# Edge attention of a graph network: running sums in static buffers, block numbers read by other engines

### Which function is being tuned?

```python
def _gat_layer(h, src, dst, Wl, bl, Wr, br, att, bias, g, b):
    xl = (h @ Wl + bl).reshape(N, H, HD)
    xr = (h @ Wr + br).reshape(N, H, HD)
    e = jax.nn.leaky_relu(xl[src] + xr[dst], NEG)
    score = jnp.einsum('ehd,hd->eh', e, att)
    m = jax.ops.segment_max(score, dst, num_segments=N)
    m = jnp.where(jnp.isfinite(m), m, 0.0)
    ex = jnp.exp(score - m[dst])
    den = jax.ops.segment_sum(ex, dst, num_segments=N)
    alpha = ex / (den[dst] + 1e-16)
    out = jax.ops.segment_sum(alpha[:, :, None] * xl[src], dst, num_segments=N)
    ...
```

### What was edited?

In edge attention the running sums stand in two static buffers, `acc[0]` and `acc[1]`, which DVE writes in turn and ACT copies into `c.acc` at the group's block after every group; `c.reset` gets a factor of 16 so that the scale becomes zero at the first group of a block. The bf16 parts of the target rows are stored once per layer to an HBM tensor, `targets`, and SP fetches those of the group's block (128 x 384 bf16) into a ring of 8 static buffers, `mine`. So DVE and PE no longer load block numbers, and ACT and SP do. In both edge passes POOL may refill a gather buffer once the product that reads it is done, instead of once the group's sum is done, and ACT hands over the next indices in an earlier stage of the pipeline.

```diff
@@ -980,12 +980,12 @@
                         sp.wait_ge(stored, 16)
 
 
-def gather_rows(g, table, rows, idxb, idx_ready, rows_in, agg_done, begun):
+def gather_rows(g, table, rows, idxb, idx_ready, rows_in, rows_used, begun):
 
     def gather(i, r):
         n = RING * i + r
         g.wait_ge(idx_ready, n + 1)
-        wait(g, agg_done, n - RING + 1)
+        wait(g, rows_used, n - RING + 1)
         g.sem_inc(begun, 1)
         for k in range(TG):
             g.indirect_dma_start(out=rows[r][:, k, :], out_offset=None, in_=table,
@@ -1339,7 +1339,7 @@
             with nc.Block() as block:
                 @block.gpsimd
                 def _(g):
-                    gather_rows(g, table, rows, idxb, idx_ready, rows_in, agg_done, begun)
+                    gather_rows(g, table, rows, idxb, idx_ready, rows_in, sum1, begun)
 
                 @block.sync
                 def _(sp):
@@ -1481,13 +1481,13 @@
                             act.wait_ge(biased, g + 1)
                             wait(act, agg_done, g - 1)
                             act.activation(g2[k][:, :, 0:D], u2[:, :, :], ACT.Gelu_apprx_tanh).then_inc(gelu2, 1)
-                            next_idx(act, c, idxb, idx_ready, rows_in, i, r)
                         if mid:
                             g, k = RING * mid[0] + mid[1], mid[1] % 2
                             act.wait_ge(sum1, g + 1)
                             wait(act, sum2, g - 1)
                             act.activation(g1[k][:, :], ps_1[k][:, :], ACT.Gelu_apprx_tanh, bias=b1c[:, 0:1]) \
                                 .then_inc(gelu1, 1)
+                            next_idx(act, c, idxb, idx_ready, rows_in, mid[0], mid[1])
                         if first:
                             i, r, _ = first
                             g = RING * i + r
@@ -1566,7 +1566,7 @@
                     step(ve.tensor_copy(apart[:, :], ps[:, 0:NG]))
                     step(ve.tensor_tensor(c.reset[:, 1:NG], apart[:, 1:NG], apart[:, 0:NG - 1], ALU.not_equal))
                     step(ve.memset(c.reset[:, 0:1], 1.0))
-                    step(ve.tensor_scalar(c.reset[:, :], c.reset[:, :], -BIG, None, ALU.mult))
+                    step(ve.tensor_scalar(c.reset[:, :], c.reset[:, :], -16 * BIG, None, ALU.mult))
 
                 @block.tensor
                 def _(pe):
@@ -1574,7 +1574,7 @@
                     pe.matmul(ps[:, 0:NG], c.ones[0:1, :], blk[:, :], start=True, stop=True).then_inc(told, 1)
 
 
-def gatv2_pass(nc, c, table, att, hots, hotts):
+def gatv2_pass(nc, c, table, att, hots, hotts, targets):
 
 
 
@@ -1599,6 +1599,8 @@
         p = [sb(f"p{k}", [P, CUT]) for k in range(2)]
         val = [sb(f"val{k}", [P, TG, HW, HEADS]) for k in range(2)]
         faded = sb("faded", [BN, HW, HEADS])
+        acc = [sb(f"acc{k}", [BN, HEADS * HW]) for k in range(2)]
+        mine = [sb(f"mine{r}", [BN, PARTS, D], BF16) for r in range(RING)]
         picked = sb("picked", [D, D])
         att1 = sb("att1", [D, HEADS])
         att4 = sb("att4", [D, HEADS])
@@ -1612,36 +1614,47 @@
...
             with nc.Block() as block:
                 @block.gpsimd
                 def _(g):
-                    gather_rows(g, table, rows, idxb, idx_ready, rows_in, agg_done, begun)
+                    gather_rows(g, table, rows, idxb, idx_ready, rows_in, val_ready, begun)
 
                 @block.sync
                 def _(sp):
-                    def load(i, r):
+                    def blocks(g, n):
+                        _, values = nc.values_load_multi_w_load_instructions(
+                            c.gblk[0:1, bass.ds(g, n)], engines=[sp.engine], min_val=0, max_val=NB - 1,
+                            skip_runtime_bounds_check_because="the sort counts the blocks that end before a group, NB - 1 at most")
+                        return values
+
+                    def load(i, r, b):
                         n = RING * i + r
                         at = bass.ds(n, 1)
                         wait(sp, agg_done, n - RING + 1)
                         sp.sem_inc(begun, 1)
                         sp.dma_start(hott[r][:, :], hotts[:, at, :].rearrange("p o f -> p (o f)")).then_inc(hots_in[r], 16)
+                        sp.dma_start(mine[r][:, :, :].rearrange("p m f -> p (m f)"),
+                                     targets[:, bass.ds(b, 1), :].rearrange("p o f -> p (o f)")).then_inc(hots_in[r], 16)
                         sp.dma_start(hot[r][:, :, :].rearrange("p q n -> p (q n)"), hots[:, at, :].rearrange("p o f -> p (o f)")) \
                             .then_inc(hots_in[r], 16)
+                    b = blocks(0, RING)
                     for r in range(RING):
-                        load(0, r)
+                        load(0, r, b[r])
                     with sp.Fori(1, NG // RING) as i:
+                        b = blocks(RING * i, RING)
                         for r in range(RING):
-                            load(i, r)
+                            load(i, r, b[r])
+                    b = blocks(NG - NG % RING, NG % RING)
                     for r in range(NG % RING):
-                        load(NG // RING, r)
+                        load(NG // RING, r, b[r])
 
                 @block.vector
                 def _(ve):
@@ -1651,7 +1664,7 @@
                     ve.tensor_reduce(att1[:, :], picked[:, :].rearrange("p (f h) -> p h f", h=HEADS), AX.X, ALU.add).then_inc(att_set, 1)
                     ve.wait_ge(att_set, 2)
                     ve.tensor_scalar(att4[:, :], att1[:, :], 0.8, None, ALU.mult).then_inc(att_cols, 1)
-                    for buf in (*sc, *parts):
+                    for buf in (*sc, *parts, *acc):
                         ins = ve.memset(buf[:, :], 0.0)
                     ins.then_inc(cut_set, 1)
                     ve.wait_ge(cut_set, 1)
@@ -1659,7 +1672,7 @@
                     def step(stages):
                         sums, weights, merge, maxima, score, _ = stages
                         if sums:
-                            i, r, b = sums
+                            i, r, _ = sums
                             g, k = RING * i + r, r % 2
                             ve.wait_ge(rows_in[r], (i + 1) * (16 * TG))
                             ve.wait_ge(p_ready, g + 1)
@@ -1669,8 +1682,7 @@
                                              p[k][:, 0:SC].rearrange("p (q h) -> p q h", q=TG).unsqueeze(2)
                                              .to_broadcast([P, TG, HW, HEADS]), ALU.mult).then_inc(val_ready, 1)
                             wait(ve, acc_done, g)
-                            ve.tensor_tensor(faded[:, :, :], c.acc[:, bass.ds(b, 1), 0:HEADS * HW]
-                                             .rearrange("p a (f h) -> p (a f) h", h=HEADS),
+                            ve.tensor_tensor(faded[:, :, :], acc[(r - 1) % 2][:, :].rearrange("p (f h) -> p f h", h=HEADS),
                                              p[k][:, SC:CUT].unsqueeze(1).to_broadcast([BN, HW, HEADS]), ALU.mult) \
                                 .then_inc(faded_ok, 1)
                         if weights:
@@ -1722,9 +1734,9 @@
                         if sums:
                             ve.wait_ge(agg_done, g + 1)
                             ve.wait_ge(faded_ok, g + 1)
-                            ve.tensor_tensor(c.acc[:, bass.ds(b, 1), 0:HEADS * HW],
-                                             faded[:, :, :].rearrange("p f h -> p (f h)").unsqueeze(1),
-                                             ps_acc[:, 0:HEADS * HW].unsqueeze(1), ALU.add).then_inc(acc_done, 1)
+                            wait(ve, kept, g - 1)
+                            ve.tensor_tensor(acc[r % 2][:, :], faded[:, :, :].rearrange("p f h -> p (f h)"),
+                                             ps_acc[:, 0:HEADS * HW], ALU.add).then_inc(acc_done, 1)
                         if maxima:
                             top(3)
                             ve.wait_ge(topped, HEADS * mg + HEADS)
@@ -1732,7 +1744,7 @@
                             ve.wait_ge(newtop, mg + 1)
                             wait(ve, p_ready, mg - 3)
                             ve.scalar_tensor_tensor(t[mr % 4][:, SC:CUT], last, reset, new, ALU.add, ALU.subtract).then_inc(drop_ready, 1)
-                    pipeline(nc, ve, c, 6, step)
+                    pipeline(nc, ve, None, 6, step)
 
                 @block.scalar
                 def _(act):
@@ -1777,9 +1789,13 @@
                             act.wait_ge(sum_e, eg + 1)
                             wait(act, sc_ready, eg - 1)
                             act.activation(bent[er % 2][:, :], ps_e[:, :], ACT.Relu).then_inc(bent_ready, 1)
+                            next_idx(act, c, idxb, idx_ready, rows_in, ei, er)
                         if sums:
-                            next_idx(act, c, idxb, idx_ready, rows_in, sums[0], sums[1])
-                    pipeline(nc, act, None, 6, step)
+                            i, r, b = sums
```

(23 more changed lines are left out.)

### Where does the old version spend its time?

One profiled execution on the slowest core, in us unless ns is written; L12 is line 12 of the kernel. 1 busy time (PEld: TensorE's weight loads), 2 busy tenths in 40 slices (PEclk: granted clock), 3 DMA queues, 4 the chain that ended last, 5 costly groups with the idle time before them and its releaser, 6 DMA issues. The chain is left out here.

```text
span 9367.5 us, 159033 instructions
## 1 busy us (share of the span) xinstructions
PE 5887.5 (63%) x47286; PEld 4910.6 (52%) x47287; DVE 5123.8 (55%) x12263; ACT 2770.6 (30%) x6099; POOL 3652.9 (39%) x3623
## 2 busy tenths in 40 slices
PE   2222215666678766888887177777773777777666
PEld 1111112655567664555555166666662666666566
DVE  7333432999668663333334466666665666666622
ACT  1000000488557552334334122222221222222211
POOL 2666650244000004555553354445442455554300
PEclk9999999888899887888888577777776777777788
DMA  4111122234324223444445133333351333333545
GB/s 155 43 44 42 43 75 92 74 124 139 113 99 158 103 81 99 114 115 118 117 114 71 35 89 86 87 87 88 88 81 47 88 87 88 89 87 88 68 177 183
DMA packets 662770, 884.50 MB, mean 94 GB/s; under 512 B 304426, under 2 KB 487255, under 8 KB 643669
## 3 DMA queue, kind: packets, MB, share of 16 engines
q1 hardware_dynamic: 553028, 674.48, 22.3%
q0 software_dynamic: 109568, 207.74, 11.7%
HBM read 648.77 MB, written 233.08 MB: 94 GB/s over the span
## 5 line engine op out<-in xcount | busy, mean ns | idle before, releaser
L991 POOL DMA_INDIRECT rows<-head_table,idxb x1760 | 1691.9, 961 | 1898.7 <-ACT idxb L1006 1243.2
L991 POOL DMA_INDIRECT rows<-source_table,idxb x880 | 844.7, 960 | 1808.4 <-ACT idxb L1011 1154.0
L1704 DVE TENSOR_REDUCE gtop<-ps_top 128x1 f32<-128x512 f32 x1760 | 1208.1, 687 | 356.9 <-remote 226.5
L1816 PE MATMUL ps_sc<-att,bent 128*128 128x4 f32 x3520 | 543.7, 278 | 672.7 <-ACT bent L1779 644.9
L362 POOL DMA_INDIRECT records<-recb,idxb x784 | 772.6, 985 | 462.2 <-issue 451.5
L1816 PEld LDWEIGHTS ps_sc<-att,bent 128*128 128x128 f32 x3520 | 506.3, 221 | 713.9 <-ACT bent L1779 684.2
L1837 PE MATMUL ps_acc<-val,hot 128*128 128x132 f32 x3520 | 745.6, 378 | 108.2 <-DVE val L1667 66.9
L1779 ACT ACTIVATE bent<-ps_e 128x512 f32<-128x512 f32 x440 | 262.8, 597 | 1672.9 <-PE ps_e L1854 1055.2
L1825 PE MATMUL ps_top<-srow,sel 128*128 128x128 bf16 x7040 | 706.0, 260 | 64.1 <-DVE gtop L1704 58.8
L1837 PEld LDWEIGHTS ps_acc<-val,hot 128*128 128x128 f32 x3520 | 661.0, 277 | 120.4 <-DVE val L1667 74.4
L1825 PEld LDWEIGHTS ps_top<-srow,sel 128*128 128x128 bf16 x7040 | 622.8, 126 | 92.0 <-DVE gtop L1704 61.8
(11 more groups left out here) (328 smaller groups left out, 12527.1 us busy)
## 6 DMA issues: line engine op xcount, KB each, us to landing
logs<-log_counts SPq DMA_DIRECT2D x75, 1600.0 KB
hot<-one_hots SPq DMA_DIRECT2D x440, 256.0 KB
wt<-edge_weights SPq DMA_DIRECT2D x50, 1600.0 KB
one_hots<-hot SPq DMA_DIRECT2D x220, 256.0 KB
hott<-one_hots_t SPq DMA_DIRECT2D x440, 128.0 KB
edge_weights<-both SPq DMA_DIRECT2D x125, 320.0 KB, 2.6
log_counts<-none SPq DMA_DIRECT2D x125, 320.0 KB, 2.2
records<-blank SPq DMA_DIRECT2D x16, 1870.0 KB
```

Of the source, the lines that this page charges most:

```text
L991: g.indirect_dma_start(out=rows[r][:, k, :], out_offset=None, in_=table, in_offset=bass.IndirectOffsetOnAxis(ap=idxb[r][:, k:k + 1], axis= ...
L1704: ve.tensor_reduce(gtop[:, h:h + 1], ps_top[h % TOPS][:, :], AX.X, ALU.max).then_inc(topped, 1)
L1816: ins = pe.matmul(ps_sc[:, q * HEADS:(q + 1) * HEADS], bent[sr % 2][:, q * P:(q + 1) * P], att4[:, :], start=True, stop=True)
```

### How long did it take before?

| what | value |
|---|---|
| time, median of 3 executions | 9348.6 us (9340.33 to 9364.49) |
| profiled execution | 9369.2 us, span 9367.5 us |
| mean granted TensorE clock | 0.843 of full speed |
| PE / PEld busy | 5887.5 us (63%) / 4910.6 us (52%) |
| DVE busy | 5123.8 us (55%) |
| ACT busy | 2770.6 us (30%) |
| POOL busy | 3652.9 us (39%) |
| first edge-attention layer, first gather to the division of its sums | 5320.4 to 7041.7 us |
| division of the second one's sums | 8876.7 us |
| DMA over the span | 94 GB/s on average, 183 GB/s in the busiest of 40 slices |

### Did it help?

New time over old: 1.0349, so slower.

The changed kernel takes 9685.6 us (median of 8 executions, 9659.7 to 9694.1) against 9356.6 us before, a ratio of 1.0349 (95% interval 1.0336 to 1.0362): 329 us slower. The forecast was 9,300 us, faster.

A forecast was written before the change was run, and what follows sets the result against it. No engine full; a ring of hand-overs between PE, ACT and DVE was taken to pace edge attention. Terms -140 - 110 + 175 + 27 = -48 us gave 9,300 us as likeliest, between 9,190 and 9,400.

The forecast's parts named there:

- the gathers released earlier: In edge attention, and expected likewise in the message pass: gathers released earlier run ahead, so the gain is nothing.
- a ring PE, ACT, DVE: Edge attention's hand-overs pacing a group, 7.8 us: PE sums at edges, ACT bends, PE scores, DVE takes maxima, back to PE.
- no wait for rows is worth anything: Edge attention, and expected in the message pass: SyncE's loads, the 98 KB fetch and earlier gathers run ahead, worth nothing.
- The saved register loads: Edge attention, VectorE: no block-number loads each turn of eight groups; about 2.7 us a turn saved, 140 us in all.
- ScalarE's new ones: Edge attention, ScalarE: register loads behind the bend, ahead of the score row, make its matmuls 3.3 us late, costing 175 us.
- TensorE's block addresses: Edge attention, TensorE: no weight block addresses computed before the sums at the edges; 0.25 us a group saved, 110 us.
- Storing the target rows: Writing the target rows, 2.46 MB a layer at 183 GB/s of the busiest slice, adds 27 us.
- The strongest way to the other side: Edge attention: matmuls wholly cover TensorE's address gaps, ScalarE's loads and copy delay every turn and some ordinary groups; near 9,400 us.

### Why was the prediction wrong?

**The main cause.** The prediction said that the gathers released earlier run ahead and are worth nothing; it priced them at zero. They are the whole loss. A gather buffer used to be refilled when PE's group sum was done, and now when DVE's product is done; the indices used to be handed over late in the step, and now early. With both put back, the changed kernel took 9391 us against 9366 before; with both alone put on the kernel before, 9769 us. The release is the half that costs: with it alone put back the changed kernel took 9115 us instead of 9686, so the early indices are a gain.

While POOL issues gathers, PE's semaphore updates come late (0.90 us on average inside a run of gathers before, 0.02 us outside), over 1 us in 419 of 1,269 cases; DVE's own lie 0.01 us behind its instructions. A group takes the 4.7 us of its four gathers and the rest behind them. Released by DVE's product, the gathers cost time in two ways. Behind most runs of four (145 of 214) the product stands behind work of DVE that has waited for a held-up update of PE, and the rest is 3.8 us (median of all) instead of 2.6. In other groups the product is done in time, the next four gathers follow at once (32 runs of eight in 1,400 us of edge attention where there had been none), PE's updates are held for 6 us and more (over 4 us late: 130 against 7), among them those of the scores and maxima at the edges, and 16.5 us go by for two groups. Either way a group takes 8.2 to 8.3 us on average, 7.7 before, and each layer 1,805 us or more instead of 1,690. The message pass, where only the gathers' timing was changed, went from 1,522 to 1,590 us and back to 1,521 when it was put back; there runs of eight were common before too (33, then 47), and how the time is lost was not looked into.

**What shows it.** That the release is the cause, the changed kernel with the release alone put back: 9115 us, a rest of 1.9 us and no run of eight in edge attention. That a wait for PE cures it, the changed kernel with the new release kept but one more wait for an update of PE, for the scores: 9322 us, a rest of 2.0 us, and no run of eight in edge attention. That it is POOL's gathers that hold PE's updates, the kernel before with its rows loaded by plain DMAs of SyncE, other rows of the same size: the updates were 0.05 us late on average, a group took 4.7 us and the whole 8326 us. Not shown is how much of the loss is the runs of eight and how much the place that the product gives the gathers in the step: both runs with the loss cured changed both.

**The step that failed.** The sum was made of terms on a ring PE, ACT, DVE, and the prediction said that in these layers "no wait for rows is worth anything". It looked only at who waits for the gathers' data, and almost nobody does. The row that mattered was in the same view of the kernel before:

```profile
POOL rows L991 <- ACT idxb L1006: 517.9, 176, 6.0
```

POOL waited 517.9 us of 1,400 for the index copy. In an ordinary group four gathers ran for 4.7 us, PE's sums at the edges became visible 1.0 us after the last of them, the bend took 0.6, the index copy 0.2, and the next four gathers began: together with the waits between them 7.3 us. The gathers were a member of the ring through what they delay, and moving their release moved the ring: the term that was put at zero measured a loss of 295 us (9391 to 9686).

**The saved register loads, said to be worth 140 us on VectorE, and ScalarE's new ones, said to cost 175 us.** They nearly cancelled, as forecast. The group that crosses the turn of the loop takes 9.7 us after and 9.65 us before, though VectorE's 3.5 us are gone and ScalarE's row copy is preceded by 2.8 us of loads. With the gathers' timing put back a turn of eight groups takes 61.7 us, against 61.4 before (means, first layer).

**TensorE's block addresses, said to be worth 110 us.** Nothing. The gaps before the sums at the edges were 32.3 and 25.2 us before and are 32.4 and 22.5 us with static weights, over as long a stretch. They had another origin. Besides, a gain there might not have shown while the ring waited for the gathers; that was not tried.

**Storing the target rows, said to cost 27 us.** From the last feature copy of the message pass to the first bend takes 268 us instead of 262 at the first layer, and from the last bend of that layer to the first of the second 151 instead of 145: about 11 us for both. All of the change but the gathers' timing costs 0.31% (0.16 to 0.45), some 25 to 30 us, where the prediction had a gain of 48 us. It is not a fixed cost: with the new gather timing in, the rest of the change made the kernel faster (9686 us against 9769 with the timing alone), which was not looked into.

**The strongest way to the other side** that was named, ScalarE's loads and copy pushing every turn, ended near 9,400 us. That is what the kernel with the gathers' timing put back takes (9391 us), but it is not what happened in the kernel as changed, 9686 us: the range lacked the gathers altogether.

### What carries over to other kernels?

A wait can be useful by what it spaces out. Before an engine that issues gathers is released earlier, look at what its running delays on other engines: compare, for each group of matmuls, the moment of the semaphore update with the drawn end, and see whether the lateness falls in that engine's busy stretches. If it does, measure the rest between runs of gathers, and try releasing them by an update of the engine they disturb, with everything else they need (here the indices) handed over early: that pair, tried here, made the kernel 2.6% faster than before instead of 3.5% slower. In one message pass with unchanged code the time still moved from 1,590 to 1,647 us between two kernels, so expect the pattern to be touchy.

### What did the runs show of the hardware?

- While POOL issues indirect gathers, PE's semaphore updates are held up, by 6 us and more behind the drawn end of the matmul (6.3 us for `ps_node` in one group). Some come between the gathers; the rest are let go 1.0 us after the last gather in an ordinary group before, and in a burst 1.4 to 1.7 us after it in the run of eight shown above. Between runs they are 0.02 to 0.04 us late. DVE's and ACT's are 0.01 us late in both kernels. The Trainium skill, SBUF — State Buffer, section on its two separate sides, says that on the engines' side only the port pair of GpSimd and DVE causes contention and that PE waits on nobody. The trace shows PE's updates delayed by what POOL does (0.90 us on average inside its runs of gathers, 0.02 us outside), so in this kernel PE's results do wait on POOL. Whether access to SBUF, of which that page speaks, is what is held up here, no run shows.
- Whether the matmuls themselves stand still, or only their updates, the trace can't tell; updates of work that takes 0.22 us each come 0.06 us apart, so at least a part is the update or the acknowledgement.
- Whether it is the descriptors that POOL makes, or their transfers, was not tried apart: the plain DMAs of SyncE changed both, at a higher rate (124 against 88 GB/s), with no lateness.
- Edge attention can run at 4.7 us a group when POOL does not gather and PE's updates are on time, against 7.3 us in the kernel before, with the same matmuls and vector work. With POOL's gathers it could not: they start 1.25 us apart, 5.0 us for the four of a group.
